# Rotated halves of q and k added by VectorE in PSUM, turns copied by ScalarE, and a preparation that keeps its products in PSUM

## The chip, the cores and the metric

The kernel runs on one core of one Trainium2 chip. The metric is the device time of one execution in microseconds (us). The five engines of the core are TensorE (PE), VectorE (DVE), ScalarE (ACT), GpSimd (POOL) and SyncE (SP, which only issues transfers here).

## The reference, cut to what matters

Two layers. Layer 0 is an LSTM-like recurrence with a lookup feed-forward part; the change leaves its work as it is. Layer 1 has two parts that matter here. The first is a gated delta rule with 16 heads of 8 features over 2 x 256 positions of 128 features:

```python
q, k, v = (dwconv_silu(hidden @ W.T, conv) for W, conv in ...)   # 4 taps
q, k = l2norm(q) * d ** -0.5, l2norm(k)        # x * rsqrt(sum(x*x) + 1e-6)
beta, g = sigmoid(hidden @ Wb.T), -exp(A_log) * softplus(hidden @ Wa.T + dt_bias)
def step(S, (qt, kt, vt, gt, bt)):
    S = S * exp(gt)
    dv = (vt - kt @ S) * bt
    S = S + outer(kt, dv)
    return S, qt @ S
```

The second is two layers of local attention (window 64, 8 heads of 64) with a feed-forward part:

```python
q, k, v = split(shift_token(x) @ wqkv)
q, k = l2norm(q) * qs, l2norm(k) * ks
q = q * cos * scale + rotate_half(q) * sin * scale
k = k * cos / scale + rotate_half(k) * sin / scale
x = x + softmax(8 * q @ k.T, masked to the window) @ v @ wo
h = layernorm(shift_token(x)) @ w1 + b1          # split into a, gate
x = x + (a * gelu(gate)) @ w2 + b2
```

## The kernel before

The program is a row of phases, each with a hand-written instruction stream for each engine and semaphores between them: layer 0 until about 660 us, `prepare_phase` until about 835 us, a short setup, `local_phase` until about 1709 us, and `finish_phase`.

`prepare_phase` makes what the delta rule needs for two positions at a time. It runs 8 groups (4 stretches c of 64 positions, two halves g). For a group, PE makes the three convolved projections (L933, four taps each) into one of two sets of PSUM banks. ACT applies silu, and SP sends the result out to memory and in again in another layout (`Y`). Then ACT squares k and q, VectorE adds the squares of each head (L1052) and ACT takes the root. VectorE inverts it, normalises K and q (L1058 and after it) and forms the pair products and sums `L`, `mi` and `m21`; POOL forms W, U and o in between. The last four operations of a group on VectorE (L1081 to L1084) multiply U by these sums and subtract them from q. All operands but the projections lie in SBUF. `keep` on SP stores the finished stretch.

`local_phase` works on 32 units (16 sequences in 2 layers), with one software-pipelined round for each value of t. In a round a unit u=t is projected, rotated and squared; v=t-1 is turned, scored and exponentiated; w=t-2 is weighed, projected back, normalised and sent through the hidden layer; x=t-3 is contracted and written. Beside it POOL runs the delta rule, four steps (`recur`) a round, with VectorE's `query` and `answer`.

The rotation of a unit's half i is `parts_of`: VectorE multiplies q and k, which PE left in the PSUM banks `q_ps` and `k_ps`, by one table into `c1` (512 wide, L1685) and the swapped halves by another into `c2` (256 wide, L1686 and L1687). The two parts are added in different places:

```python
pe.matmul(out, c1[:, i, at], m["ident"][:], start=True, stop=False)     # q: by TensorE, L1269
ins = pe.matmul(out, c2[:, i, at], m["ident"][:], start=False, stop=True)  # L1270
ch.link(pool.tensor_tensor(c1[:, i, INNER:], c1[:, i, INNER:], c2[:, i, INNER:], ALU.add))  # k: by POOL, L1596
```

Each of the four turns of a round (q and k of two halves) is then copied from PSUM to `qT` or `kT` by VectorE (`keep_qk`, L1655). The order of the calls in the `for t` loop at the end of each engine's block is the order in which that engine executes, and an engine waits where a call's semaphore is not yet there. ACT loads its table twice a round (L1520 ahead of the exponentials, and one ahead of the gelus).

## Time and profile before

| | |
|---|---|
| median of three runs | 1746.73 us (1743.39 to 1746.84) |
| the profiled execution's own time | 1750.27 us |
| its span in the trace | 1748.5 us |
| busy in the span: PE, DVE, ACT, POOL | 1485.4 (85%), 1396.6 (80%), 1106.2 (63%), 1087.6 (62%) us |

The span is the part of the execution that the trace covers. Busy time is the time in which an engine executed at least one instruction; waits are not in it. A stretch of the span can have another engine at its limit than the whole.

### The profile page before, as it was taken

The page shows a single profiled execution, that of the slowest core. Times are in us where ns is not written, and L with a number is a line of the kernel's source. Part 1 is how long each engine was busy: PE and PEld are TensorE (multiplying, and loading weights), DVE is VectorE, ACT ScalarE, POOL GpSimd, SP SyncE. Part 2 cuts the span into 40 slices and gives each one's busy share as a digit, 9 for nine tenths or more (in the row PEclk, how much of TensorE's full clock was granted, in tenths as well). Part 3 has the DMA queues.
Part 4 walks back from the last instruction along what each step waited for, and adds up shares of the span by engine and source line. Part 5 has one row for each costly group of instructions (what it writes and reads, how often), then busy time and mean ns, then how long its engine had stood idle before and what let it go on. Part 6 is the DMA issues. An engine that isn't in the chain of part 4 may idle for free. (4 is left out here: it accounts for less than half of the span.)

```text
span 1748.5 us, 32743 instructions
## 1 busy us (share of the span) xinstructions
PE 1485.4 (85%) x11081; PEld 1101.9 (63%) x11144; DVE 1396.6 (80%) x2637; ACT 1106.2 (63%) x3167; POOL 1087.6 (62%) x1524
## 2 busy tenths in 40 slices
...
GB/s 99 129 286 213 229 245 210 285 226 221 252 223 280 249 48 148 220 199 120 114 14 36 39 15 35 39 39 38 31 39 39 10 39 39 39 31 38 17 4 145
DMA packets 147820, 206.49 MB, mean 118 GB/s; under 512 B 67779, under 2 KB 100933, under 8 KB 147525
## 3 DMA queue, kind: packets, MB, share of 16 engines
...
q8 instruction: 89, 1.46, 0.3%
...
## 5 line engine op out<-in xcount | busy, mean ns | idle before, releaser
L304 POOL DMA_INDIRECT l_rows<-in_table,l_idx x256 | 291.0, 1137 | 206.7 <-issue 69.2
L592 ACT ACTIVATE l_rows<-l_rows,l_act 128x128 f32<-128x128 f32 x1024 | 306.2, 387 | 2.1
L450 PE MATMUL l_acc<-l_rows,ident 128*128 128x128 f32 x2048 | 259.0, 285 | 39.3 <-ACT l_rows L592 38.9
L450 PEld LDWEIGHTS l_acc<-l_rows,ident 128*128 128x128 f32 x2048 | 248.7, 200 | 52.6 <-ACT l_rows L592 46.2
L1457 ACT ACTIVATE lo_s_ps<-lo_s_ps,lo_nmx,lo_rn 128x128 f32<-128x128 f32 x512 | 223.6, 444 | 10.5 <-DVE lo_nmx L1698 9.5
L673 DVE TENSOR_TENSOR l_rows<-l_rows,xn_tok 128x2048 f32<-128x2048 f32 x64 | 155.5, 2430 | 57.9 <-DMA l_rows<-in_table,l_idx 57.9
L1576 POOL TENSOR_TENSOR lo_de_kS<-lo_de_S,lo_de_ops 128x384 f32<-128x384 f32 x128 | 139.4, 1089 | 23.2 <-DMA lo_de_ops<-scratch_ops 14.3
L674 DVE TENSOR_REDUCE l_dot<-l_rows 128x16 f32<-128x2048 f32 x64 | 146.3, 2286 | 2.2
L416 PE MATMUL l_S<-top_out,l_AT 128*128 128x144 f32 (+3 forms) x832 | 120.8, 293 | 7.1 <-ACT l_AT L583 7.1
L416 PEld LDWEIGHTS l_S<-top_out,l_AT 128*128 128x128 f32 (+2 forms) x832 | 108.9, 195 | 27.7 <-issue 15.3
L392 PE MATMUL l_log<-l_xT,top_in 128*128 128x512 f32 (+1 forms) x192 | 105.7, 635 | 11.8 <-ACT l_AT L583 9.7
L1596 POOL TENSOR_TENSOR lo_c<-lo_c 128x512 f32<-128x512 f32 x64 | 81.3, 1270 | 50.2 <-DVE lo_c L1687 49.5
L1457 ACT ACTIVATION_READ_ACCUMULATOR lo_s_ps<-lo_s_ps,lo_nmx,lo_rn 128x1 f32 x512 | 111.1, 217 | 0.0
L583 ACT ACTIVATE l_AT<-l_log,top_bias 128x512 f32<-128x512 f32 (+1 forms) x96 | 62.2, 680 | 69.3 <-PE l_log L408 60.1
L1582 POOL TENSOR_TENSOR lo_de_outer<-lo_de_dv,lo_de_ops 128x256 f32<-128x256 f32 x128 | 80.3, 627 | 10.0
L1341 PE MATMUL lo_h_ps<-lo_oT,wo 128*128 128x256 f32 x256 | 65.6, 400 | 21.6 <-ACT lo_oT L1471 21.6
L1696 DVE TENSOR_REDUCE lo_nmx<-lo_s_ps 128x4 f32<-128x512 f32 x128 | 81.5, 676 | 2.3 <-PE lo_s_ps L1292 2.3
L1241 PE MATMUL lo_q_ps<-wqkv,lo_hT 128*128 128x512 f32 x128 | 71.6, 642 | 11.8 <-DVE lo_c L1687 8.1
L1662 DVE TENSOR_REDUCE lo_ss<-lo_sq 128x16 f32<-128x1024 f32 x64 | 77.7, 1214 | 3.1 <-ACT lo_sq L1439 2.1
L1710 DVE TENSOR_TENSOR lo_prob<-lo_s_ps,lo_rsum 128x1024 f32<-128x1024 f32 x64 | 78.3, 1224 | 2.2
L1471 ACT COPY lo_oT<-lo_o_ps 128x512 f32<-128x512 f32 x64 | 38.2, 597 | 64.4 <-PE lo_o_ps L1331 64.4
L1578 POOL TENSOR_TENSOR lo_de_kS<-lo_de_kS 128x128 f32<-128x128 f32 x128 | 68.4, 534 | 10.0
...
## 6 DMA issues: line engine op xcount, KB each, us to landing
...
l_rows<-in_table,l_idx POOLq DMA_INDIRECT x256, 6.0
...
```

The lines of the kernel that those rows point to most:

```text
L304: pool.indirect_dma_start(rows[L][:, r % SLOTS, p, :], None, a[f"table{L}"], bass.IndirectOffsetOnAxis(ap=at[:, p:p + 1], axis=0)).then_in ...
L392: ins = pe.matmul(log_ps[n % 2][0:width_of(k), :], w["top_in"][:, at_of(k):at_of(k) + width_of(k)], xT[:, h % 3, :], start=True, stop=(d = ...
L416: mm = lambda out, q, j, c0, c1, start: pe.matmul(out, at(q, j), w["top_out"][0:width_of(q), q, c0:c1], start=start, stop=True, skip_group ...
L450: ins = pe.matmul(out, m["ident"][:], rows[L][:, r % SLOTS, p, (FAN + f) * D:(FAN + f + 1) * D], start=False, stop=(L == 5 and k == PICK - ...
L592: ins = act.activation(z, z, ACT.Copy, scale=actv[L][:, r % 2, k:k + 1])
L673: ch.link(dve.tensor_tensor(prod, prod, x, ALU.mult))
L674: ch.link(dve.tensor_reduce(four(dot[L][:]), prod, AX.X, ALU.add))
L1457: ins = act.activation(here, here, ACT.Exp, scale=rn[:, v % 2, j, 2 * k + e:2 * k + e + 1], bias=nmx[:, j, e, k:k + 1], accum_out=sums[:, ...
L1576: link(pool.tensor_tensor(kS[:], both, by_key(n, U0, 3), ALU.mult))
L1582: link(pool.tensor_tensor(outer[:], dv[:].rearrange("p (i g v) -> p i g v", g=2, v=HD).unsqueeze(4).broadcast_to([P, 2, 2, HD, HD]), by_ke ...
L1596: ch.link(pool.tensor_tensor(c1[:, i, INNER:], c1[:, i, INNER:], c2[:, i, INNER:], ALU.add))
L1696: ins = dve.tensor_reduce(nmx[:, j, e, :], s_ps[:, e, :].rearrange("p (k t) -> p k t", t=P), AX.X, ALU.max, negate=True)
```

## The change

In the local rounds VectorE adds the two rotated parts of q as of k: `cross` writes the swapped products to `c2`, `along` multiplies `q_ps` and `k_ps` in place in PSUM, and `add_parts` writes the sum to `c1`. A turn of q is then four transposes, as that of k was, and POOL keeps only the scaling of k. ACT makes the four copies of the turns. `normalise` is split from its reciprocal, and the four engines get new orders; VectorE ends its round with `output` and the second `normalise`, which stood early in the next round.

In the preparation K, q, the products, L, `mi`, `m21` and the inverse roots lie in PSUM while VectorE works on them, and ACT copies K and the sums to SBUF for POOL. The inverse root is made by ACT (a logarithm and two exponentials) and the sum of squares by one reduction. Three projection banks in place of six remain, so that PE waits for the silu of the group just before. ACT runs its silus two groups ahead, and SP's stores have other places. `norms(r)` in layer 0 is only a renaming.

The new orders of a round of the local phase (u, v, w, x as above; a number is the half or the part):

```
PE:   weigh(w,0) turn_qk(v,0,q) contract(x) project(u,0) turn_qk(v,0,k) turn_prob(w,1,0) turn_qk(v,1,q) scores(v,0) turn_prob(w,1,1)
      turn_qk(v,1,k) weigh(w,1) turn_out(x) out_proj(w) project(u,1) center(w) turn_prob(v,0,0) variance(w) scores(v,1) turn_prob(v,0,1) hidden(w,0..2)
ACT:  table; exps(w,1) keep_q(v,0) squares(u,0) keep_o(w,0) keep_k(v,0) keep_q(v,1) keep_v(u,0) keep_pT(w,1,0) keep_pT(w,1,1) keep_k(v,1) keep_o(w,1)
      exps(v,0) keep_out(x) squares(u,1) keep_v(u,1) square_c(w) keep_pT(v,0,0) root(w) o_roots(w) norm_roots(u) keep_pT(v,0,1) table; gelu(w,0..2)
DVE:  cross(u,0) along(u,0) maxima(v,0) add_parts(u,0) sums_of(u,0) query(v) residual(w) inverse(v,0) normalise(v,0) sums_of(u,1) floors(u) cross(u,1)
      normed(w) along(u,1) maxima(v,1) gate(w,0) o_normalise(w) gate(w,1) gate(w,2) add_parts(u,1) answer(v,0) output(w) answer(v,1) inverse(v,1) normalise(v,1)
POOL: recur x2, scale_k(u,0), recur x2, scale_k(u,1)
```

and the order of a group n of the preparation on ACT: `silu(n+2,0) keep_K(n) silu(n+2,1) squares(n+1) silu(n+2,2) keep_m(n) roots(n+1)`. Ahead of its loop ACT makes the silus of groups 0 and 1, the exponentials of the gates (that of e before that of be), `squares(0)` and `roots(0)`, and VectorE calls `sums(0)` ahead of its work on be. The diff, without these orders; of VectorE's group loop it shows the added side:

```diff
+L, mm = sb("L", [P, 2, NC]), sb("mm", [P, 2, CT + NC])
...
-bank = [ps(f"ps{k}") for k in range(8)]
+bank = [ps(f"ps{k}") for k in range(3)]
+K_ps, q_ps, tw_ps = ps("K"), ps("q"), ps("tw")
+z_ps = [ps(f"z{k}") for k in (0, 1)]
+rt_ps = z_ps[0][:, 0:2 * CT].rearrange("p (k t) -> p k t", k=2)
+th_ps = [z_ps[k][:, c0:c0 + HD * NC].rearrange("p (n d) -> p n d", d=HD) for k, c0 in ((1, 0), (0, 128))]
+mm_ps, L_ps = z_ps[1][:, 256:256 + CT + NC], z_ps[1][:, 384:384 + NC]
+mi_ps, m21_ps = mm_ps[:, 0:CT], mm_ps[:, CT:]
...
-        if j % 6 == 4 and j > 6:
-            keep(j // 6 - 1)
-    keep(T // CT - 1)
+        if j in (14, 20):
+            keep((j - 14) // 6)
+    for c in (T // CT - 2, T // CT - 1):
+        keep(c)
...
-            if n >= 2:
-                pe.wait_ge(silued.sem, silued.after(n - 2, k + 1))
+            if n:
+                pe.wait_ge(silued.sem, silued.after(n - 1, k + 1))
...
     def squares(n):
         if n:
-            act.wait_ge(rooted.sem, rooted.after(n - 1))
+            act.wait_ge(ss_ready.sem, ss_ready.after(n - 1))
         for k, x in enumerate("kq"):
             act.wait_ge(y_in[x][n % 2].sem, y_in[x][n % 2].after(n // 2))
-            ins = act.activation(sq[:, k], Y[x][:, n % 2], ACT.Square)
+            ins = act.activation(sq[:, k].rearrange("p t d -> p d t"), Y[x][:, n % 2], ACT.Square)
         ins.then_inc(squared.sem, 1)

     def roots(n):
         act.wait_ge(ss_ready.sem, ss_ready.after(n))
+        act.activation(lss[:], ss[:], ACT.Ln, bias=m["cols"][:, COLS["eps6"]:COLS["eps6"] + 1]).then_inc(logged.sem, 1)
+        act.wait_ge(logged.sem, logged.after(n))
         if n:
             act.wait_ge(Q_ready.sem, Q_ready.after(n - 1))
-        act.activation(rt[:], sq[:, :, 0, :], ACT.Sqrt, bias=m["cols"][:, COLS["eps6"]:COLS["eps6"] + 1]).then_inc(rooted.sem, 1)
-
-    for k in range(3):
-        silu(0, k)
+        act.activation(rt_ps[:, 0, :], lss[:, 0, :], ACT.Exp, scale=-0.5)
+        act.activation(rt_ps[:, 1, :], lss[:, 1, :], ACT.Exp, scale=-0.5, bias=lnhd[:]).then_inc(rooted.sem, 1)
+
+    def keep_K(n):
+        c, g = groups[n]
+        if c >= 2 and g == 0:
+            act.wait_ge(kept[c % 2].sem, kept[c % 2].after(c // 2 - 1))
+        act.wait_ge(K_ready.sem, K_ready.after(n))
+        act.copy(field(K0, c, g), K_ps[:].rearrange("p (n i d) -> p n i d", i=2, d=HD)).then_inc(K_kept.sem, 1)
+        act.copy(ops[:, c % 2, :, A0 + HD * g:A0 + HD * (g + 1)], one(times(aq, c, g)[:, :, 1])).then_inc(A_kept.sem, 1)
+
+    def keep_m(n):
+        if n >= 2:
+            act.wait_ge(pool_done.sem, pool_done.after(n - 2))
+        act.wait_ge(m_ready.sem, m_ready.after(n))
+        act.copy(mm[:, n % 2, :], mm_ps).then_inc(m_kept.sem, 1)
...
-        pool.wait_ge(K_ready.sem, K_ready.after(n))
+        pool.wait_ge(K_kept.sem, K_kept.after(n))
...
+    def sums(n):
+        dve.wait_ge(squared.sem, squared.after(n))
+        if n:
+            dve.wait_ge(logged.sem, logged.after(n - 1))
+        dve.tensor_reduce(ss[:], sq[:], AX.X, ALU.add).then_inc(ss_ready.sem, 1)
...
+    sums(0)
...
+        Kp, qp, tw = (t[:].rearrange("p (n i d) -> p n i d", i=2, d=HD) for t in (K_ps, q_ps, tw_ps))
         dve.wait_ge(rooted.sem, rooted.after(n))
+        dve.tensor_tensor(Kp.rearrange("p n i d -> p d n i"), by_d(Y["k"][:, b]), over_d(byt(rt_ps[:, 0, :])), ALU.mult).then_inc(K_ready.sem, 1)
+        dve.tensor_tensor(qp.rearrange("p n i d -> p d n i"), by_d(Y["q"][:, b]), over_d(byt(rt_ps[:, 1, :])), ALU.mult).then_inc(Q_ready.sem, 1)
+        dve.wait_ge(K_kept.sem, K_kept.after(n))
+        if n >= 2:
+            dve.wait_ge(pool_done.sem, pool_done.after(n - 2))
+        n1 = ch.mark(dve.tensor_tensor(th_ps[0], Kp[:, :, 1, :], K[:, :, 0, :], ALU.mult))
+        dve.wait_ge(Q_ready.sem, Q_ready.after(n))
+        n2 = ch.mark(dve.tensor_tensor(tw, qp, K, ALU.mult))
+        ch.wait(n1)
+        n3 = ch.mark(dve.tensor_reduce(L_ps, th_ps[0], AX.X, ALU.add))
+        n4 = ch.mark(dve.tensor_tensor(th_ps[1], qp[:, :, 1, :], K[:, :, 0, :], ALU.mult))
+        ch.wait(n3)
+        dve.tensor_tensor(L[:, b], L_ps, times(ab, c, g)[:, :, 1], ALU.mult).then_inc(L_ready.sem, 1)
+        ch.wait(n4)
+        n5 = ch.mark(dve.tensor_reduce(m21_ps, th_ps[1], AX.X, ALU.add))
+        ch.wait(n2)
+        n6 = ch.mark(dve.tensor_reduce(mi_ps.rearrange("p (n i) -> p n i", i=2), tw, AX.X, ALU.add))
+        ch.wait(n5)
+        dve.tensor_tensor(m21_ps, m21_ps, times(al, c, g)[:, :, 1], ALU.mult).then_inc(m_ready.sem, 1)
         if c >= 2 and g == 0:
             dve.wait_ge(kept[c % 2].sem, kept[c % 2].after(c // 2 - 1))
+        n7 = ch.mark(dve.tensor_tensor(q, qp, wide(times(aq, c, g)), ALU.mult))
+        if n + 1 < N:
+            sums(n + 1)
+        dve.wait_ge(U_ready.sem, U_ready.after(n))
+        dve.tensor_tensor(K[:, :, 0, :], Kp[:, :, 0, :], one(times(al, c, g)[:, :, 1]), ALU.mult)
+        ch.wait(n6)
+        dve.wait_ge(m_kept.sem, m_kept.after(n))
+        n8 = ch.mark(dve.tensor_tensor(tw, U, wide(byt(mi_ps)), ALU.mult))
         dve.wait_ge(m_ready.sem, m_ready.after(n))
+        n9 = ch.mark(dve.tensor_tensor(th_ps[0], U[:, :, 0, :], one(m21_ps), ALU.mult))
+        ch.wait(n8)
+        nA = ch.mark(dve.tensor_tensor(q, q, tw, ALU.subtract))
+        ch.wait(nA)
+        dve.tensor_tensor(q[:, :, 1, :], q[:, :, 1, :], th_ps[0], ALU.subtract).then_inc(dve_done.sem, 1)
         dve.wait_ge(dve_done.sem, dve_done.after(n))
...
-            pe.wait_ge(parts.sem, parts.after(v, i + 1))
+            pe.wait_ge(q_summed.sem, q_summed.after(v, i + 1))
...
         for k in range(NP):
             out, at = dst[:, k * P:(k + 1) * P], slice(w * INNER + k * P, w * INNER + (k + 1) * P)
-            if w:
-                ins = pe.transpose(out, c1[:, i, at], m["ident"][:])
-            else:
-                pe.matmul(out, c1[:, i, at], m["ident"][:], start=True, stop=False)
-                ins = pe.matmul(out, c2[:, i, at], m["ident"][:], start=False, stop=True)
+            ins = pe.transpose(out, c1[:, i, at], m["ident"][:])
...
     def scores(v, j):
         par = v % 2
-        pe.wait_ge(f2_kept.sem, f2_kept.after(v, 2 * j + 2))
+        pe.wait_ge(q_kept.sem, q_kept.after(v, j + 1))
+        pe.wait_ge(k_kept.sem, k_kept.after(v, j + 1))
...
+    def keep_k(v, i):
+        act.wait_ge(f2_full.sem, f2_full.after(v, 2 * i + 2))
+        if v >= 2:
+            act.wait_ge(s_full.sem, s_full.after(v - 2))
+        act.copy(kT[:, v % 2, :, i * P:(i + 1) * P], turn_bank("qk", 2 * i + 1)[:].rearrange("p (k t) -> p k t", t=P)).then_inc(k_kept.sem, 1)
+
+    def keep_q(v, i):
+        act.wait_ge(f2_full.sem, f2_full.after(v, 2 * i + 1))
+        if v >= 2:
+            act.wait_ge(s_full.sem, s_full.after(v - 2))
+        act.copy(qT[:, v % 2, :, i * P:(i + 1) * P], turn_bank("qk", 2 * i)[:].rearrange("p (k t) -> p k t", t=P)).then_inc(q_kept.sem, 1)
...
-    def rotate(u):
-        ch.begin(u)
-        recur(HB * u)
-        recur(HB * u + 1)
-        for i in (0, 1):
-            pool.wait_ge(parts.sem, parts.after(u, i + 1))
-            ch.link(pool.tensor_tensor(c1[:, i, INNER:], c1[:, i, INNER:], c2[:, i, INNER:], ALU.add))
-            if i == 0:
-                recur(HB * u + 2)
-                recur(HB * u + 3)
-                pool.wait_ge(rn_ready.sem, rn_ready.after(u))
-            z = c1[:, i, INNER:].rearrange("p (h j) -> p h j", j=DH)
-            pool.tensor_tensor(z, z, rn[:, u % 2, i, HEADS:].unsqueeze(2).broadcast_to([P, HEADS, DH]), ALU.mult).then_inc(rot_ready.sem, 1)
-            pool.wait_ge(rot_ready.sem, rot_ready.after(u, i + 1))
-
-    for u in range(U):
-        rotate(u)
+    def scale_k(u, i):
+        pool.wait_ge(parts.sem, parts.after(u, i + 1))
+        pool.wait_ge(rn_ready.sem, rn_ready.after(u))
+        z = c1[:, i, INNER:].rearrange("p (h j) -> p h j", j=DH)
+        pool.tensor_tensor(z, z, rn[:, u % 2, i, HEADS:].unsqueeze(2).broadcast_to([P, HEADS, DH]), ALU.mult).then_inc(rot_ready.sem, 1)
+        pool.wait_ge(rot_ready.sem, rot_ready.after(u, i + 1))
+
...
-    def keep_qk(v, i, w):
-        dve.wait_ge(f2_full.sem, f2_full.after(v, 2 * i + w + 1))
-        if v >= 2:
-            dve.wait_ge(s_full.sem, s_full.after(v - 2))
-        dst = kT if w else qT
-        dve.tensor_copy(dst[:, v % 2, :, i * P:(i + 1) * P], turn_bank("qk", 2 * i + w)[:].rearrange("p (k t) -> p k t", t=P)).then_inc(f2_kept.sem, 1)
...
-    def parts_of(u, i):
+    heads = lambda ap: ap.rearrange("p (h j) -> p h j", j=DH)
+    both, H2 = ((0, q_ps), (1, k_ps)), DH // 2
+    rot = lambda u, i, a, c, j0, j1: m["tab"][:, u // B, a, c, i, j0:j1].unsqueeze(1).broadcast_to([P, HEADS, j1 - j0])
+
+    def cross(u, i):
         n = 2 * u + i
-        if u:
-            dve.wait_ge(f2_full.sem, f2_full.after(u - 1, 2 * i + 2))
-        tab = m["tab"]
         dve.wait_ge(sq_ready.sem, n + 1)
-        for a, src in ((0, q_ps), (1, k_ps)):
-            pj = src[:].rearrange("p (h j) -> p h j", j=DH)
+        if n:
+            dve.wait_ge(parts.sem, n)
+        for a, src in both:
+            d2 = heads(c2[:, a * INNER:(a + 1) * INNER])
+            dve.tensor_tensor(d2[:, :, 0:H2], heads(src[:])[:, :, H2:DH], rot(u, i, a, 1, 0, H2), ALU.mult)
+            dve.tensor_tensor(d2[:, :, H2:DH], heads(src[:])[:, :, 0:H2], rot(u, i, a, 1, H2, DH), ALU.mult).then_inc(crossed.sem, 1)
+
+    def along(u, i):
+        for a, src in both:
+            dve.wait_ge(crossed.sem, crossed.after(u, 2 * i + a + 1))
+            dve.tensor_tensor(heads(src[:]), heads(src[:]), rot(u, i, a, 0, 0, DH), ALU.mult).then_inc(rotated.sem, 1)
+
+    def add_parts(u, i):
+        for a, src, done in ((0, q_ps, q_summed), (1, k_ps, parts)):
             w = slice(a * INNER, (a + 1) * INNER)
-            d1 = c1[:, i, w].rearrange("p (h j) -> p h j", j=DH)
-            d2 = c2[:, i, w].rearrange("p (h j) -> p h j", j=DH)
-            tb = lambda c, j0, j1: tab[:, u // B, a, c, i, j0:j1].unsqueeze(1).broadcast_to([P, HEADS, j1 - j0])
-            H2 = DH // 2
-            dve.tensor_tensor(d1, pj, tb(0, 0, DH), ALU.mult)
-            dve.tensor_tensor(d2[:, :, 0:H2], pj[:, :, H2:DH], tb(1, 0, H2), ALU.mult)
-            ins = dve.tensor_tensor(d2[:, :, H2:DH], pj[:, :, 0:H2], tb(1, H2, DH), ALU.mult)
-        ins.then_inc(parts.sem, 1)
+            dve.wait_ge(rotated.sem, rotated.after(u, 2 * i + a + 1))
+            if u:
+                dve.wait_ge(f2_full.sem, f2_full.after(u - 1, 2 * i + a + 1))
+            dve.tensor_tensor(c1[:, i, w], src[:], c2[:, w], ALU.add).then_inc(done.sem, 1)
...
+    def inverse(v, j):
+        if v:
+            dve.wait_ge(pn_ready.sem, pn_ready.after(v - 1, j + 1))
+        dve.wait_ge(prob_ready.sem, prob_ready.after(v, 2 * j + 2))
+        dve.reciprocal(rsum[:, j, :], sums[:, j, :]).then_inc(rsum_ready.sem, 1)
+
     def normalise(v, j):
-        if j == 0:
-            chp.begin(v)
-        else:
-            chp.unit, chp.n = v, 1
-        dve.wait_ge(prob_ready.sem, prob_ready.after(v, 2 * j + 2))
-        chp.link(dve.reciprocal(rsum[:, j, :], sums[:, j, :]))
+        dve.wait_ge(rsum_ready.sem, rsum_ready.after(v, j + 1))
```

## Rows read from the trace of the kernel before

**Rows 1.** Windows: start:end, us, busy (x instructions) of PE, PEld, DVE, ACT, POOL; PEclk; DMA share; GB/s

```profile
704.00:835.00 131.00, 58.47 (x116) 23.73 (x114) 122.80 (x177) 39.23 (x55) 78.46 (x72) 0.74 0.58 179
922.00:1655.00 733.00, 708.11 (x6235) 525.23 (x6292) 660.37 (x1221) 557.54 (x1638) 597.22 (x1048) 1.00 0.14 33
```

**Rows 2.** Timeline of PE, local rounds: start us, us, engine, line, operation, xcount [idle before]

```profile
921.94 0.44 PE L1328 MATMUL lo_o_ps<-lo_pT,lo_V 128*64 128x128 f32 x4
...
1303.66 0.39 PE L1269 MATMUL lo_ft_ps<-ident,lo_c 128*128 128x128 f32 x2
...
1305.45 1.46 PE L1375 MATMUL lo_h_ps<-lo_gg,w 128*128 128x256 f32 x6
1306.75 0.60 PE L1267 MATMUL lo_ft_ps<-ident,lo_c 128*128 128x128 f32 x4
1307.18 0.39 PE L1269 MATMUL lo_o_ps<-ident,lo_c 128*128 128x128 f32 x2
...
1310.69 0.38 PE L1279 MATMUL lo_s_ps<-mask,ident 128*128 128x512 bf16 x1
...
1312.03 0.34 PE L1331 MATMUL lo_o_ps<-lo_pT,lo_VE 128*64 128x64 f32 x4
...
1313.91 1.99 PE L1341 MATMUL lo_h_ps<-lo_oT,wo 128*128 128x256 f32 x8 [0.68 <-ACT lo_oT L1471]
...
1652.26 1.03 PE L1369 MATMUL lo_h_ps<-lo_hn,w 128*128 128x256 f32 x4
...
1654.95 0.44 PE L1328 MATMUL lo_o_ps<-lo_pT,lo_V 128*64 128x128 f32 x4
```

**Rows 3.** Timeline of DVE, one local round

```profile
1309.17 0.69 DVE L1655 COPY lo_qT<-lo_o_ps 128x512 f32<-128x512 f32 x1 [0.48 <-PE lo_o_ps L1270]
1309.78 0.68 DVE L1685 TENSOR_TENSOR lo_c<-lo_q_ps,tab 128x512 f32<-128x512 f32 x1
1310.38 0.41 DVE L1686 TENSOR_TENSOR lo_c<-lo_q_ps,tab 128x256 f32<-128x256 f32 x1
1310.71 0.41 DVE L1687 TENSOR_TENSOR lo_c<-lo_q_ps,tab 128x256 f32<-128x256 f32 x1
...
1317.97 0.20 DVE L1706 RECIPROCAL lo_rsum<-lo_sums 128x8 f32<-128x8 f32 x1
...
1319.34 1.21 DVE L1662 TENSOR_REDUCE lo_ss<-lo_sq 128x16 f32<-128x1024 f32 x1
```

**Rows 4.** Timeline of ACT, one local round

```profile
1300.58 1.28 ACT L1520 ACT_TABLE_LOAD   x1
...
1305.38 0.61 ACT L1471 COPY lo_oT<-lo_o_ps 128x512 f32<-128x512 f32 x1
```

**Rows 5.** Timeline of DVE, preparation: three groups of it

```profile
721.39 1.15 DVE L1052 TENSOR_TENSOR pr_sq<-pr_sq 128x512 f32<-128x512 f32 x2
...
724.33 1.04 DVE L1058 TENSOR_TENSOR pr_ops<-pr_Yk,pr_rt 128x512 f32<-128x512 f32 x1
...
735.86 1.38 DVE L1083 TENSOR_TENSOR pr_t<-pr_ops,pr_m 128x256 f32<-128x256 f32 x1
...
819.35 1.15 DVE L1052 TENSOR_TENSOR pr_sq<-pr_sq 128x512 f32<-128x512 f32 x2
...
833.78 0.42 DVE L1083 TENSOR_TENSOR pr_t<-pr_ops,pr_m 128x256 f32<-128x256 f32 x1
```

**Rows 6.** Timeline of PE, preparation: two of a group's three projections

```profile
671.05 3.70 PE L933 MATMUL pr_ps<-xT_pad,pr_wq 128*128 128x512 f32 x8
674.59 3.60 PE L933 MATMUL pr_ps<-xT_pad,pr_wk 128*128 128x512 f32 x8
```

**Rows 7.** Timeline of PE: the same scores after a long wait and in a full round

```profile
890.83 0.65 PE L1313 MATMUL lo_ft_ps<-ident,lo_prob 128*128 128x128 f32 x4 [4.11 <-DVE lo_prob L1710]
...
891.84 1.75 PE L1292 MATMUL lo_s_ps<-lo_kT,lo_qT 64*64 64x128 f32 x32
...
1320.93 1.10 PE L1292 MATMUL lo_s_ps<-lo_kT,lo_qT 64*64 64x128 f32 x32
```

More of the change, by code:

```diff
@@ L1380, in turn_out @@
                 if x + 2 < U:
[L1381 removed]
+                    pe.wait_ge(k_kept.sem, k_kept.after(x + 2))
                 for i in (0, 1):
@@ L1419, in _ @@
-                if lw:
-                    variance(w)
-                if lv:
-                    scores(v, 1)
-                    turn_prob(v, 0, 1)
-                if lw:
-                    hidden(w, 0)
-                    hidden(w, 1)
-                    hidden(w, 2)
+                if on(t - 2):
+                    weigh(t - 2, 0)
+                if on(t - 1):
+                    turn_qk(t - 1, 0, 0)
+                if on(t - 3):
+                    contract(t - 3)
+                if on(t):
+                    project(t, 0)
@@ new lines, in _ @@
+                if on(t - 1):
+                    turn_qk(t - 1, 0, 1)
+                if on(t - 2):
+                    turn_prob(t - 2, 1, 0)
+                if on(t - 1):
+                    turn_qk(t - 1, 1, 0)
+                    scores(t - 1, 0)
+                if on(t - 2):
+                    turn_prob(t - 2, 1, 1)
+                if on(t - 1):
+                    turn_qk(t - 1, 1, 1)
+                if on(t - 2):
+                    weigh(t - 2, 1)
+                if on(t - 3) and t - 3 >= B:
+                    turn_out(t - 3)
@@ new lines, in _ @@
+                if on(t - 2):
+                    out_proj(t - 2)
+                if on(t):
+                    project(t, 1)
+                if on(t - 2):
+                    center(t - 2)
+                if on(t - 1):
+                    turn_prob(t - 1, 0, 0)
+                if on(t - 2):
+                    variance(t - 2)
+                if on(t - 1):
+                    scores(t - 1, 1)
+                    turn_prob(t - 1, 0, 1)
+                if on(t - 2):
+                    hidden(t - 2, 0)
+                    hidden(t - 2, 1)
+                    hidden(t - 2, 2)
@@ new lines, in _ @@
+                if on(t):
+                    keep_v(t, 0)
+                if on(t - 2):
+                    keep_pT(t - 2, 1, 0)
+                    keep_pT(t - 2, 1, 1)
+                if on(t - 1):
+                    keep_k(t - 1, 1)
+                if on(t - 2):
+                    keep_o(t - 2, 1)
+                if on(t - 1):
+                    exps(t - 1, 0)
+                if on(t - 3) and t - 3 >= B:
+                    keep_out(t - 3)
+                if on(t):
+                    squares(t, 1)
+                    keep_v(t, 1)
@@ new lines, in _ @@
+                if on(t - 2):
+                    square_c(t - 2)
+                if on(t - 1):
+                    keep_pT(t - 1, 0, 0)
+                if on(t - 2):
+                    root(t - 2)
+                    o_roots(t - 2)
+                if on(t):
+                    norm_roots(t)
+                if on(t - 1):
+                    keep_pT(t - 1, 0, 1)
+                if on(t - 2):
+                    gelu(t - 2, 0)
+                    gelu(t - 2, 1)
+                    gelu(t - 2, 2)
```

265 lines of the change are left out of this document (94 added, 171 removed).

## Prediction

> **What bounds the kernel now.** I read the page's busy shares first; over the whole span PE leads, but the change touches two stretches only, so the windows of these two come next, then the timelines of the engines inside them. The two stretches have different limits [rows 1].
>
> The local rounds. Each round begins with L1328. Thirty of these starts are in the window, from 921.94 to 1654.95, so a round takes 733.0 / 29 = 25.28 us [rows 2]. Busy time per round (the windows row by 29): PE 24.4, DVE 22.8, POOL 20.6, ACT 19.2 [rows 1]. PE fills the round, at a granted clock of 1.00; its only real gap that recurs is 0.68 ahead of the output projection, behind a copy of ACT [rows 2]. VectorE is close behind. So a microsecond taken from PE counts until VectorE, or a chain across engines, becomes the limit, at most 2.5 us lower.
>
> The preparation. Between 704 and 835 us VectorE is busy for 122.8 of 131.0 us, POOL for 78.5, PE for 58.5, ACT for 39.2 [rows 1]. A group takes (819.35 - 721.39) / 6 = 16.33 us, by the starts of its first add, six groups apart [rows 5]. VectorE is the limit. It is also slower than its work: the 256-wide product L1083, both operands in SBUF, takes 1.38 us while POOL works and 0.42 in the last group, when POOL is done. In the local rounds, with POOL busy for four fifths of the time, the 256-wide products that read PSUM and one SBUF operand keep to 0.41 [rows 3]. So what lengthens it seems to be two SBUF operands beside a working POOL.
>
> **Local rounds, part by part.** PE: a q turn lasts from 1303.66 to 1305.45, 1.79 us; a k turn of four transposes 0.43 [rows 2]. Two q turns a round become like k's: 2 x (1.79 - 0.43) = 2.72 less, so 21.7 of work are left. VectorE loses four copies at 0.61 each and gains four adds of 512, which I take at the 0.60 of a 512-wide product that reads PSUM (start to start) [rows 3]: together nothing, and its 22.8 stay. Products of `cross` and `along` are those it did before; `along` writes into PSUM, which no row of VectorE here shows. Its bounds are 0.60 (the same product into SBUF) and 1.04 (the strided 512-wide product of the preparation [rows 5]); in shape it is the first, so I take 0.60. ACT gains four copies at 0.61 [rows 4], and has 19.2 + 2.4 = 21.7 at most. POOL loses its adds and falls below 20.6. Both have room. Three engines now lie at 21.7 to 22.8, so what decides is the order.
>
> I walked the new order for the chain that returns to itself. It starts at the end of the second normalise (unit w). Works in order: turn of the probabilities 0.43 (four transposes, as a k turn), q turn 0.43, scores 1.34 (1310.69 to 1312.03), second turn of probabilities 0.43, ACT's copy 0.61, weighing 0.78 (two blocks of four, 0.44 and 0.34), copy 0.61, eight exponentials 3.52 (from 1300.58 + 1.28 to 1305.38): 8.15 us [rows 2, 4]. Then VectorE, in order: reciprocal and normalise 1.37, sums 1.21, floors 0.2 (as the small reciprocal), four cross products at 0.33 start to start, the layer norm's product 0.41: 4.51 us [rows 3]. Then PE's hidden layer 2.69 (1652.26 to 1654.95), the last gelu at the price of a 256-wide operation, about 0.43, the table load 1.28, the exponentials 3.52, reciprocal and normalise 1.37: 9.29 us. The works sum to 21.95; for eight hand-overs between engines I add 0.2 each, an estimate from the output projection's wait, 0.68 behind a copy of 0.61, taken high. That is 23.55. VectorE's own floor is 22.8, and 0.75 us of waits gives the same. So I take 23.55 us for a round, and 29 rounds save 1.73 x 29 = 50 us. For the ramps at both ends I add nothing.
>
> Waits added by the new order: the second normalise ends VectorE's round, and behind it wait only the next round's rotations, whose projection PE makes while ACT's exponentials run; if ACT's squares, which the rotation also waits for, come late, VectorE has that wait of 0.75 in hand. `output` stands late too; its reader, turn and next layer's load, have a round. PE's `project(u,1)` waits for both adds of `add_parts(u,0)`, which come just after the maxima, a third of a round ahead of it. The turn copies on ACT stand behind the exponentials; ACT's room of 1.8 us covers that, and each copy that fell on the chain would cost 0.61.
>
> The bounds: 22.8 a round (nothing waits) saves 72; with the four `along` products at 1.04 VectorE needs 24.6 and 29 rounds save 20.
>
> **Preparation, part by part.** VectorE's group from the nearest rows [rows 3, 5], start to start: the two strided normalisations 0.9 each (between 0.60 and 1.04), five 512-wide operations at 0.60 to 0.69 (3.1, a reduction included), seven 256-wide at 0.33 to 0.41 (2.4, two reductions included), two small ones 0.3 together, and the sum of squares, 1.21 as the local reduction of the same width. That is 8.8 instead of 15.4 (122.8 / 8). ACT gets the two exponentials, a logarithm, three copies and their tables: 39.2 / 8 = 4.9, plus 3 x 0.6 for wide work and one to two loads of 1.28 [rows 4], 8 to 9 us. It stays off the limit.
>
> So another engine sets the pace. POOL has 78.5 / 8 = 9.8 a group, a little less if VectorE contends less. PE's three projections need 3 x 3.54 = 10.6 (671.05 to 674.59) [rows 6], and with one bank set it can no longer run two groups ahead; two groups are made before the loop's second starts, six come in it. I take 6 x 10.6 + 2 x 9.8 = 83 us in place of 131.0: 48 less. Lower bound: VectorE's 8.8 x 8 = 70, saving 61. Upper bound: the transfers. The window's DMA share is 0.58 of 131.0, so 76 us of transfers at full use [rows 1]; at four fifths of it 95 us, saving 36. The loads and gates before the loop give about 1 us, since be's exponential no longer stands ahead of e's.
>
> A rule of the Trainium skill speaks against this part: "VectorE: DVE Perf Modes", in its section on the TRN2 errata, gives VectorE a fixed 58 cycles from SBUF and 120 from PSUM. At 0.96 GHz that is 65 ns more for each instruction that now reads PSUM; for some 16 a group over 8 groups it would be 8 us, and the sum 8 higher. The trace shows 0.41 from PSUM beside 0.42 from SBUF for 256 elements [rows 3, 5], so I leave it out.
>
> **Sum.** 1750.3 (the profiled execution) - 50 - 48 - 1 = 1651. The median of the runs is 3.5 below the profiled execution, so I predict 1648.
>
> **The rivals.** (1) VectorE's writes in place into PSUM cost 1.04: a local round takes 24.6, the saving there is 20 and not 50, the time 1678. Against it: plain unit-stride operands. (2) The preparation is bound by its transfers, at 95 us, 12 more than forecast: 1660. For it: the DMA share of 0.58 with VectorE in the way. (3) The new order stalls and a round keeps its 25.28, as with exponentials of ACT late by four copies: 1747 - 49 = 1698. (4) Slower: TensorE falls to the lower of its two clock levels. After a wait of 4.11 us the 32 scores took 1.75 us, in a full round 1.10 [rows 7], 1.59 times. With 21.7 of work in 23.55 PE has gaps of 1.8 a round in place of under 1. If all its work took 1.59 times, a round would be 34.5; half of it, 28.1, which gives 1648 + 29 x 4.55 = 1780. The change loses from the point where a round passes 25.28 + 49 / 29 = 27.0 us, that is 24% more PE work, 40% of it at the lower level. Against it: the 0.68 gap of each round now leaves the clock at 1.00. That a part does nothing can't be: the second matmul of every q turn is gone from the program.
>
> **How the numbers follow.** The forecast holds with 0.62 (its own range 1626 to 1666: a round between 22.8 and 24.15), rival 1 with 0.12, 2 with 0.12, 3 with 0.08, 4 with 0.06. The best bounds give 1747 - 72 - 61 - 1 = 1613; rivals 1 and 2 together 1690. The range 1613 to 1700 takes all in but the fourth and the tails of the third. A difference of 0.2% is about what a measurement of this kernel can tell from no change. Faster 0.92, same 0.02, slower 0.06: all cases but the fourth are faster by more than 1%, and a mild case of the fourth is the "same".
>
> **What would show it.** Local: starts of L1328's successor 23.55 apart, q turns of 0.43, PE busy 21.7 of it and VectorE about 97% busy; `along` at 0.6 and not 1.04; the clock still 1.00. Preparation: a group near 10.4 us, VectorE busy under 9, the product with U at 0.42 with POOL working, and PE or POOL without gaps. Wrong if PE's clock falls, if ACT's copies leave the exponentials waiting, or if the DMA share of the loop is near 0.8 with every engine idle behind it.

## The result, and the profile after

The changed kernel takes 1660.3 us (median of 8 runs, 1655.5 to 1662.1); before, beside it, 1746.8 (8 runs). The ratio is 0.950, with a 95% interval from 0.949 to 0.952. The forecast was 1648. Of the 12 us between them some 8 are the local rounds, as the profile will show; the rest is mostly that the profiled execution after stands 1.5 us below its median, where that of before stood 3.5 above.

The windows of the changed kernel, in the columns of [rows 1]: the group loop of the preparation, thirty local rounds.

```profile
700.00:785.00 85.00, 55.18 (x121) 23.51 (x120) 64.06 (x135) 60.91 (x96) 58.10 (x70) 0.83 0.87 270
862.00:1584.00 722.00, 663.97 (x5724) 459.75 (x5782) 658.83 (x1253) 642.62 (x1814) 535.04 (x1011) 1.00 0.15 34
```

In the loop VectorE's busy time fell from 122.8 to 64.1 us and POOL's from 78.5 to 58.1, and the DMA share rose from 0.58 to 0.87. In the rounds, per round of 24.0 us, PE is busy for 22.1, VectorE for 22.0, ACT for 21.4, POOL for 17.8; the clock stays at 1.00. No engine fills the round.

VectorE's timeline, with the ends of the loop, one full local round and the ends of thirty:

```profile
699.77 0.69 DVE L1098 TENSOR_TENSOR pr_K<-pr_Yk,pr_z 128x512 f32<-128x512 f32 x1
...
722.66 1.22 DVE L1061 TENSOR_REDUCE pr_ss<-pr_sq 128x128 f32<-128x1024 f32 x1 [8.90 <-ACT pr_sq L965]
...
784.49 0.42 DVE L1132 TENSOR_TENSOR pr_qt<-pr_qt,pr_z 128x256 f32<-128x256 f32 x1
...
862.78 1.22 DVE L1776 TENSOR_TENSOR lo_prob<-lo_s_ps,lo_rsum 128x1024 f32<-128x1024 f32 x1
...
1188.82 1.22 DVE L1776 TENSOR_TENSOR lo_prob<-lo_s_ps,lo_rsum 128x1024 f32<-128x1024 f32 x1
...
1191.31 0.69 DVE L1745 TENSOR_TENSOR lo_q_ps<-lo_q_ps,tab 128x512 f32<-128x512 f32 x1
...
1199.38 0.20 DVE L1769 RECIPROCAL lo_rsum<-lo_sums 128x8 f32<-128x8 f32 x1 [0.55 <-ACT lo_s_ps L1505]
...
1203.42 0.47 DVE L1786 SCALAR_TENSOR_TENSOR lo_hn<-lo_h_ps,cols,lo_rstd 128x256 f32<-128x256 f32 x1
...
1212.62 0.20 DVE L1769 RECIPROCAL lo_rsum<-lo_sums 128x8 f32<-128x8 f32 x1 [0.56 <-ACT lo_s_ps L1505]
1212.86 1.23 DVE L1776 TENSOR_TENSOR lo_prob<-lo_s_ps,lo_rsum 128x1024 f32<-128x1024 f32 x1
...
1584.16 1.22 DVE L1776 TENSOR_TENSOR lo_prob<-lo_s_ps,lo_rsum 128x1024 f32<-128x1024 f32 x1
```

Thirty rounds take 1584.16 - 862.78 = 721.4, 24.05 each; the typical one 24.03. The loop ends 85.1 us after its first product. The gain by stretches, from the two profiled executions (91.5 us together): the loop's start comes 4 us earlier (1.9 of it because layer 0, whose work the change leaves as it is, ended earlier: PE's first work of the preparation starts between 659 and 667 us in the runs), the loop is 45 us shorter, from the first product of the local phase's normalise to the last it is 755.9 us in place of 794.9 (39 less in 31 rounds), and of the two ends of the local phase one is 1 longer and one 4 shorter.

The waits of the changed kernel between 700 and 800 us (engine, tile, line and releaser: us in total, times, longest us):

```profile
ACT pr_sq L965 <- DMA pr_Yk<-scratch_k: 16.2, 3, 9.5
...
DVE pr_ss L1061 <- ACT pr_sq L965: 14.0, 3, 8.9
...
PE pr_ps L943 <- ACT pr_stage_v L958: 5.2, 1, 5.2
```

VectorE is idle for 21 of the loop's 85 us, and 14 of them are these three waits: ACT's squares wait for the transfers of Y, and VectorE's sums wait for ACT. So the transfers seem to hold the loop; `late_first` below tests it.

### The profile page after: what moved, and what is told of

Same layout as the page of the kernel before. It is cut to its first block and busy times, and to the rows that moved or that the text cites. A ratio compares the mean times of both kernels' runs of the same rounds, so it can differ in the third digit from the quotient of the medians.

```text
span 1657.0 us, 31487 instructions
## 1 busy us (share of the span) xinstructions
PE 1405.9 (85%) x10313; PEld 1013.9 (61%) x10376; DVE 1321.6 (80%) x2597; ACT 1204.5 (73%) x3342; POOL 988.5 (60%) x1461
## 5 line engine op out<-in xcount | busy, mean ns | idle before, releaser
L451 PE MATMUL l_acc<-l_rows,ident 128*128 128x128 f32 x2048 | 263.2, 290 | 39.1 <-ACT l_rows L593 38.9
L451 PEld LDWEIGHTS l_acc<-l_rows,ident 128*128 128x128 f32 x2048 | 254.7, 204 | 50.6 <-ACT l_rows L593 44.2
L1641 POOL TENSOR_TENSOR lo_de_kS<-lo_de_S,lo_de_ops 128x384 f32<-128x384 f32 x128 | 128.5, 1004 | 14.6 <-DMA lo_de_ops<-scratch_ops 4.6
L1659 POOL TENSOR_TENSOR lo_c<-lo_c,lo_rn 128x512 f32<-128x512 f32 x64 | 66.7, 1043 | 110.1 <-ACT lo_rn L1554 107.6
L1643 POOL TENSOR_TENSOR lo_de_kS<-lo_de_kS 128x128 f32<-128x128 f32 x128 | 73.5, 574 | 10.0
L1318 PE MATMUL lo_ft_ps<-ident,lo_c 128*128 128x128 f32 x384 | 59.4, 277 | 19.7 <-DVE lo_gg L1793 13.1
```

Source lines behind the costliest of these rows:

```text
L451: ins = pe.matmul(out, m["ident"][:], rows[L][:, r % SLOTS, p, (FAN + f) * D:(FAN + f + 1) * D], start=False, stop=(L == 5 and k == PICK - ...
L1641: link(pool.tensor_tensor(kS[:], both, by_key(n, U0, 3), ALU.mult))
```

## The experiments

The times are medians of four runs; each stands beside the kernel before on the same chip.

**The two parts alone.** Before, with the changed `local_phase` or the changed `prepare_phase` put in whole.

> The local rounds of the change with the preparation of before. Theory (the two parts add up): in the traces the rounds are 39 us shorter, their end 4 and their beginning 1 longer, so 42 us less than before, 1705, and the round stays at 24.03. Rival (the parts depend on each other, as through where the clock stands when the rounds begin): the round is not 24.03, or the two parts alone sum to something other than 86 us.

> The preparation of the change with the local rounds of before. Theory: the loop of the preparation starts 4 us earlier and is 46 us shorter, so about 48 to 50 us less than before, 1697 to 1699, and the local round stays at 25.2. Rival: less than 45, because what follows the loop (weights, first rounds) waits for transfers that are still under way.

Measured: 1708.5 us (0.978, from 0.975 to 0.981) and 1701.1 us (0.974, 0.971 to 0.977), beside 1747.3. That is 39 and 46 us less, 85 together, where both gave 86: the parts add up, though each alone is 2 to 4 us short of what I expected. The round is 24.04 in the first and 25.14 to 25.35 in the second, as in the kernels they come from.

**The preparation's operands in SBUF again.**

```diff
-        K_ps, q_ps, tw_ps = ps("K"), ps("q"), ps("tw")
+        K_ps, q_ps, tw_ps = (x[:].rearrange("p a t -> p (a t)") for x in (u, w_, p))
+        zs = [x[:].rearrange("p a t -> p (a t)") for x in (zt, e)]
...
-        rt_ps = z_ps[0][:, 0:2 * CT].rearrange("p (k t) -> p k t", k=2)
+        rt_ps = zs[0][:, 0:2 * CT].rearrange("p (k t) -> p k t", k=2)
```

(and the same for `th_ps`, `mm_ps` and `L_ps`; the tiles taken are those of the gates, which are read no more.)

> The changed kernel, but K, q, the products, sums and roots of the preparation's groups lie in SBUF again; order, copies and ScalarE's root stay. Theory (two SBUF operands of VectorE beside a working POOL lengthen both): the products take up to 1.4 us for 256 wide and 1.0 to 2 for 512 wide in place of 0.42 and 0.69, the loop goes from 85 to 105 to 125 us, the time to 1680 to 1700. Rival (the saving came from the order, the one reduction and ScalarE's root): products stay near 0.42 and 0.69, or lengthen only in the shade of the transfers: 1660, within 5 us.

Measured: 1681.7 us, 21 more than the change (0.962, 0.959 to 0.965). The window of its loop, VectorE's timeline in it, and POOL's around the first of these:

```profile
705.00:810.50 105.50, 55.50 (x121) 22.49 (x120) 102.99 (x135) 63.03 (x96) 71.60 (x72) 0.80 0.68 218
```

```profile
707.86 1.25 DVE L1104 TENSOR_TENSOR pr_e<-pr_u,pr_ops 128x256 f32<-128x256 f32 x1
709.03 0.68 DVE L1106 TENSOR_TENSOR pr_p<-pr_w_,pr_ops 128x512 f32<-128x512 f32 x1
...
714.14 1.55 DVE L1127 TENSOR_TENSOR pr_p<-pr_ops,pr_e 128x512 f32<-128x512 f32 x1
...
716.38 1.20 DVE L1131 TENSOR_TENSOR pr_qt<-pr_qt,pr_p 128x512 f32<-128x512 f32 x1
```

```profile
707.15 1.67 POOL L1041 TENSOR_TENSOR pr_ops<-pr_ops,pr_abm 128x512 f32<-128x512 f32 x1
710.61 0.63 POOL L1043 TENSOR_TENSOR pr_t<-pr_ops,pr_L 128x256 f32<-128x256 f32 x1 [1.79 <-DVE pr_L L1111]
```

The same instructions in the same order need 103 us of VectorE in place of 64, and 71.6 of POOL in place of 58.1. The loop is VectorE's again, at 105 us. So the place of the operands is worth 20 us of the loop's 45, and order, root and the one reduction, which no run separates, the other 25. SBUF by itself is not the cause: while POOL waits, from 708.8 to 710.6, the 512-wide product at 709.03 takes 0.68, what it takes from PSUM in the changed kernel (0.69). In the Trainium skill, "SBUF — State Buffer", section "Who interferes with whom", a VectorE instruction with both inputs in SBUF contends with a GpSimd instruction that reads SBUF, and outside the two-port modes one with at most one input there does not; the trace agrees, with 1.25 us where POOL works, beside 0.43 for the same product of K in the changed kernel.

**The local adds with two SBUF operands.**

```diff
 def along(u, i):
...
+        if u:
+            dve.wait_ge(f2_full.sem, f2_full.after(u - 1, 2 * i + a + 1))
-        dve.tensor_tensor(heads(src[:]), heads(src[:]), rot(u, i, a, 0, 0, DH), ALU.mult)
+        dve.tensor_tensor(heads(c1[:, i, a * INNER:(a + 1) * INNER]), heads(src[:]), rot(u, i, a, 0, 0, DH), ALU.mult)
...
-        dve.tensor_tensor(c1[:, i, w], src[:], c2[:, w], ALU.add)
+        dve.tensor_tensor(c1[:, i, w], c1[:, i, w], c2[:, w], ALU.add)
```

> The changed kernel, but the local rotation's products go to SBUF and not in place into PSUM, so that the four adds of a round read two SBUF operands. Theory (two SBUF operands contend with POOL): an add takes 1.0 to 1.4 us in place of 0.69; VectorE gets 1.3 to 2.8 us more a round, of which its 1.5 us of waits hide a part, so the round is 24.3 to 25.5 and the time 1668 to 1705. Rival (no contention here): adds stay at 0.69 and the time at 1660. It also tells whether writing in place into PSUM costs VectorE anything: then the products get shorter than 0.69.

Measured: 1661.1 us (0.951, 0.948 to 0.953), the change's time; the round is 24.04. VectorE's groups of this kernel (busy, mean ns), then those of the changed kernel, then POOL's in the two:

```profile
L1753 DVE TENSOR_TENSOR lo_c<-lo_c 128x512 f32<-128x512 f32 x128 | 85.9, 710 | 0.0
L1747 DVE TENSOR_TENSOR lo_c<-lo_q_ps,tab 128x512 f32<-128x512 f32 x64 | 43.4, 678 | 0.0
```

```profile
L1745 DVE TENSOR_TENSOR lo_q_ps<-lo_q_ps,tab 128x512 f32<-128x512 f32 x64 | 44.0, 688 | 0.0
...
L1753 DVE TENSOR_TENSOR lo_c<-lo_q_ps,lo_c 128x512 f32<-128x512 f32 x64 | 43.6, 681 | 0.0
```

```profile
L1647 POOL TENSOR_TENSOR lo_de_outer<-lo_de_dv,lo_de_ops 128x256 f32<-128x256 f32 x128 | 119.5, 934 | 10.0
```

```profile
L1647 POOL TENSOR_TENSOR lo_de_outer<-lo_de_dv,lo_de_ops 128x256 f32<-128x256 f32 x128 | 80.2, 626 | 10.0
```

Two things follow. Writing in place into PSUM costs 10 ns (688 against 678), so rival 1 is out. And the contention is there, but here POOL pays most of it (626 to 934 ns for this product, 1.9 us a round in all), with slack enough to hide it; the adds pay 30 ns, and VectorE 0.5 us a round in all. The theory, 1.0 to 1.4 us for an add, was wrong on who pays: in the preparation VectorE pays 39 us and POOL 13.5, here POOL nearly all, and the price counts only where the paying engine sets the pace.

**Turn copies by VectorE; q's sum by TensorE.** The first moves `keep_q` and `keep_k` into VectorE's order (one ahead of `cross(u,0)`, two behind it, one behind the maxima). The second, in short (`along` then writes q's product to `c1`, and each half has its own `c2`):

```diff
-                    ins = pe.transpose(out, c1[:, i, at], m["ident"][:])
+                    if w:
+                        ins = pe.transpose(out, c1[:, i, at], m["ident"][:])
+                    else:
+                        pe.matmul(out, c1[:, i, at], m["ident"][:], start=True, stop=False)
+                        ins = pe.matmul(out, c2[:, i, at], m["ident"][:], start=False, stop=True)
...
-                for a, src, done in ((0, q_ps, q_summed), (1, k_ps, parts)):
+                for a, src, done in ((1, k_ps, parts),):
```

> The changed kernel, with the four copies of the q and k turns of a round by VectorE again, in the new order. Theory (VectorE has 22.5 us of work a round and 1.5 us of waits, ScalarE some slack): VectorE gets 4 x 0.61 = 2.4 us more, so the round is at least 24.9, more likely 25.5, and the time 1688 to 1710. Rival (the cycle through ScalarE's exponentials and gelus sets the round, and it gets shorter without four copies): the round stays within 0.3 of 24.03.

> The changed kernel, with the two parts of q added by TensorE again (eight matmuls in a q turn), VectorE adding k alone, in the new order. TensorE gets 2.72 us more a round, VectorE 1.2 less. Theory (TensorE has room, but one q turn lies on the cycle that sets the round): 0.43 becomes 1.79 on the cycle and TensorE has 24.1 of work, so the round is 24.9 to 25.4 and the time 1685 to 1702. Rival (VectorE sets the round): it falls by up to 1.2, to 22.8 to 23.5, and the time to 1625 to 1645.

Measured: 1715.8 us (0.982, 0.978 to 0.985), a round of 25.67; and 1728.8 us (0.989, 0.985 to 0.993), a round of 26.29, which is more than before. PE's longest wait in a round of the first, and 25 rounds of the second as a window:

```profile
1114.69 0.63 PE L1318 MATMUL lo_ft_ps<-ident,lo_c 128*128 128x128 f32 x4 [1.82 <-DVE lo_qT L1746]
```

```profile
967.27:1624.95 657.68, 622.58 (x5427) 455.51 (x5426) 541.75 (x1000) 539.79 (x1514) 447.32 (x850) 1.00 0.14 32
```

With the copies on VectorE, PE waits 1.82 us for one that stands behind the normalise. With q's sum on PE, PE is busy for 622.6 of 657.7 us, 24.9 a round, and four short waits of PE make up the other 1.4; I had left too little for these gaps. So the new order alone is no gain: with PE's old work it is 1.1 us a round slower than the old order. The 2.7 us off PE are what pays, and moving the copies to ACT is what lets VectorE take the adds.

**The delta rule's read-out left out.**

```diff
-  ins = dve.tensor_tensor(qS[:, i].rearrange("p (a v k) -> p a v k", v=HD, k=HD), states, q, ALU.mult)
+  ins = dve.tensor_tensor(qS[:, i].rearrange("p (a v k) -> p a v k", v=HD, k=HD)[:, 0:1], states[:, 0:1], q[:, 0:1], ALU.mult)
```

> The changed kernel with fifteen sixteenths of VectorE's two products of the delta rule's read-out (`query`, 1.93 us a round) left out, so that the delta rule's output is wrong and VectorE has about 1.7 us less of work a round. Theory (the round is a cycle of hand-overs through TensorE, ScalarE and VectorE, on which these products don't lie; VectorE waits 0.55 for the exponentials right behind them): VectorE's wait grows by as much, the round stays within 0.2 of 24.03 and the time within 7 us of 1660. Rival (VectorE, 92% busy, sets the round): the round falls to 22.3 to 22.6 and the time to 1605 to 1620.

Measured: 1660.8 us (0.951, 0.949 to 0.952), a round of 24.05. VectorE's two instructions take 0.75 in place of 1.93 us, and the next one waits longer:

```profile
1203.81 0.75 DVE L1686 TENSOR_TENSOR lo_de_qS<-lo_de_S,lo_de_qo 128x64 f32<-128x64 f32 x2
1205.26 0.42 DVE L1781 TENSOR_TENSOR lo_y<-xT_pad,lo_h_ps 128x256 f32<-128x256 f32 x1 [0.71 <-PE lo_h_ps L1390]
```

1.2 us less of VectorE's work a round changed nothing. VectorE's sum is not what sets the round.

**Edits to the cycle itself.** `exps_split` puts two exponentials ahead of `keep_o(w,1)`; `table_hidden` puts the table load ahead of `keep_pT(v,0,1)` and `hidden(w,0)` ahead of `turn_prob(v,0,1)`; the third has both, a split `project(u,1)` and the early weights of below.

```diff
 # ScalarE, exps_split
+                    exps(t - 1, 0, range(2))
                     keep_o(t - 2, 1)
-                    exps(t - 1, 0)
+                    exps(t - 1, 0, range(2, 8))
 # ScalarE, table_hidden
+                    act.preload_act_table_set("gelu_and_others")
                     keep_pT(t - 1, 0, 1)
```

> The changed kernel, with the first two of the eight exponentials of unit v's first half ahead of ScalarE's copy of the weighed values (`keep_o(w,1)`), in whose wait of 0.80 us they fit. Theory (the round is a cycle of hand-overs with two branches that meet at the layer norm's product: the exponentials and VectorE behind them, and the output projection, centre, variance and root; in the trace the root is ready at 1203.36 and VectorE takes it at 1203.42): the first branch gets 0.8 shorter, the second not, so the round falls by less than 0.2 and the time to 1655 to 1660. Rival (only the first branch counts): 0.8 a round, 25 us, 1635.

> The changed kernel, with the table load for the gelus ahead of the last copy of turned probabilities and the first part of the hidden layer ahead of the turn that this copy waits for. Theory (the part of the cycle from the layer norm's product to the next exponentials, where the hidden layer waits 0.4 us and the first gelu waits for its table load): 0.3 to 0.6 less a round, so 23.4 to 23.75 and 1641 to 1651. Rival (VectorE's own order sets the round): 24.03 and 1660.

> Both of these edits, with the centring ahead of the projection of v, the variance and root ahead of a turn and a copy, and the local weights loaded at the start of the preparation. Theory (both branches of the cycle get 0.8 shorter, its end 0.3 to 0.6): a round of 22.7 to 23.2, near VectorE's 22.1 of work, 26 to 41 us less, and 10 less in the preparation: 1609 to 1624. Rival (VectorE or TensorE bind before): a round of 23.4 to 24.03, 1631 to 1650.

Measured: 1666.2 us (0.954, 0.952 to 0.956), 1668.2 (0.954, 0.952 to 0.956) and 1668.1 (0.954, 0.953 to 0.956); rounds of 24.18, 24.26 and 24.55. All three are slower than the change, so my reckoning of what each would free was wrong. A typical round of `exps_split`, VectorE and PE, then one of `table_hidden`:

```profile
1093.24 1.23 DVE L1781 TENSOR_TENSOR lo_prob<-lo_s_ps,lo_rsum 128x1024 f32<-128x1024 f32 x1
...
1103.17 0.20 DVE L1774 RECIPROCAL lo_rsum<-lo_sums 128x8 f32<-128x8 f32 x1
...
1105.21 1.22 DVE L1723 TENSOR_REDUCE lo_ss<-lo_sq 128x16 f32<-128x1024 f32 x1 [0.58 <-ACT lo_sq L1487]
```

```profile
1100.34 1.99 PE L1390 MATMUL lo_h_ps<-lo_oT,wo 128*128 128x256 f32 x8 [0.81 <-ACT lo_oT L1522]
```

```profile
1192.51 1.23 DVE L1780 TENSOR_TENSOR lo_prob<-lo_s_ps,lo_rsum 128x1024 f32<-128x1024 f32 x1
```

```profile
1207.64 1.13 PE L1418 MATMUL lo_h_ps<-lo_hn,w 128*128 128x256 f32 x4
...
1209.91 1.07 PE L1418 MATMUL lo_ft_ps<-lo_hn,w 128*85 128x256 f32 x4
```

```profile
1211.01 0.47 ACT L1565 ACTIVATE lo_gg<-lo_ft_ps,b_local 85x256 f32<-85x256 f32 x1 [0.43 <-PE lo_ft_ps L1418]
```

In `exps_split` the copy `keep_o` came 0.1 later, so the output projection did (a wait of 0.81 for 0.68), and behind it the projection of u, its squares and VectorE's sums: 0.58 of waiting where there was none. From the end of the normalise (1094.47) to the reciprocal it is 8.70 us in place of 9.34, and yet the round is 0.15 longer, about what the output projection is late. So of the two branches the one through the output projection was the longer. In `table_hidden` the first part of the hidden layer begins 13.90 us after the end of the normalise (1193.74), in place of 14.25; but the turn now stands between it and the rest, the last part begins at 16.17 in place of 15.98, and the last gelu waits 0.43. What the two edits show is that branches of nearly equal length close the round; an edit that shortens one lengthens another. The third was not taken apart.

**When the local weights load.**

```diff
+            for k in m["late"]:                       # late_first: at the start of SP's stream
+                sp.dma_start(m[k][:], a[k]).then_inc(late.sem, 16)
             sp.wait_ge(z_kept.sem, z_kept.after(NG - 1))
...
-                if j == 6:
-                    for k in m["late"]:
-                        sp.dma_start(m[k][:], a[k]).then_inc(late.sem, 16)
+                if 8 <= j < 8 + len(m["late"]):       # late_spread, in its place
+                    k = m["late"][j - 8]
+                    sp.dma_start(m[k][:], a[k]).then_inc(late.sem, 16)
```

> The changed kernel, with the loads of the local weights (4 MB) issued at the very start of the preparation and not after the sixth of its transfers. Theory (the groups wait for transfers: ScalarE's squares for 16 us, VectorE behind them for 14): the long wait of 9 us in the second group goes, the loop falls from 85 to 75 to 79 us, of which up to 5 us come back before it, as the gates' transfers queue behind the weights: time 1650 to 1658. Rival (another engine takes over): the loop stays within 2 us of 85.

> The changed kernel, with the loads of the local weights issued one at a time, one after each step of the transfers from the ninth on. Theory (a burst of 4 MB delays the group's loads): the 9 us wait goes; the transfers of the loop are as many, 76 us at full use, so the loop falls to 78 to 82 and the time to 1653 to 1657. Rival (the sum of the transfers binds, not the burst): the waits only move to later groups and the loop stays at 85.

Measured: 1650.3 us (0.944, 0.941 to 0.948) and 1656.0 us (0.948, 0.944 to 0.952). The loop of `late_first` and its waits:

```profile
699.60:774.10 74.50, 51.85 (x121) 22.46 (x120) 64.19 (x135) 61.41 (x96) 58.33 (x70) 0.88 0.84 247
```

```profile
ACT pr_sq L964 <- DMA pr_Yk<-scratch_k: 5.1, 2, 3.1
...
DVE pr_ss L1060 <- ACT pr_sq L964: 3.5, 2, 2.0
```

The loop is 74.5 us instead of 85.1, VectorE busy for 86% of it, and the start of the loop did not move (699.60). So the transfers held the changed loop, and `late_first` is the fastest version here, about 10 us below the change; with `late_spread` the loop takes 80.7 us. So of the 10.6 us that the loop gains, spreading the same loads gives 4.4, and keeping them out of it the other 6.2: the burst and the sum of the transfers both count.

## Why the prediction was nearly right

**PE's work, the adds, the copies.** q turns became four transposes, PE fell from 24.4 to 22.1 a round (21.7 forecast), VectorE stayed (22.8 to 22.0), ACT rose to 21.4 (21.7). Adds take 0.68 and `along` 0.69, 0.60 from start to start, as assumed. VectorE is 91% busy, not 97%. `q_by_tensor` and `copies_by_vector` show both moves are needed.

**The local chain.** Forecast 23.55, measured 24.03. By its three legs: from the end of the normalise (1190.04) to the reciprocal (1199.38) 9.34, forecast 8.15 and 1.0 for hand-overs; from there to the end of the layer norm's product (1203.89) 4.51, as forecast; from there to the end of the next normalise (1214.09) 10.20, forecast 9.29 and 0.6. The first leg is 0.19 too small, with errors both ways: the weighing takes 1.20 (eight blocks of four, of which I had counted two, 0.78), and a hand-over 0.04 to 0.10 in place of 0.2. The third leg is too small by 0.31, and there PE comes by a branch that I had not walked. From the output projection at 1195.80 it goes through the projection of u, the centre, the variance and `scores(v,1)` without another wait that the trace shows, and then takes `turn_prob(v,0,1)`, which stands ahead of the hidden layer. So the hidden layer begins 0.40 after its operand, and gelu, table load and exponentials follow it without a gap:

```profile
1193.92 0.34 PE L1380 MATMUL lo_o_ps<-lo_pT,lo_VE 128*64 128x64 f32 x4 [0.24 <-ACT lo_pT L1513]
...
1194.79 0.33 PE L1380 MATMUL lo_o_ps<-lo_pT,lo_V 128*64 128x64 f32 x4
1195.80 1.99 PE L1390 MATMUL lo_h_ps<-lo_oT,wo 128*128 128x256 f32 x8 [0.68 <-ACT lo_oT L1519]
...
1202.77 1.10 PE L1341 MATMUL lo_s_ps<-lo_kT,lo_qT 64*64 64x128 f32 x32
1203.80 0.66 PE L1362 MATMUL lo_ft_ps<-ident,lo_prob 128*128 128x128 f32 x4
1204.29 1.03 PE L1418 MATMUL lo_h_ps<-lo_hn,w 128*128 128x256 f32 x4
...
1206.98 0.77 PE L1377 MATMUL lo_o_ps<-lo_pT,lo_V 128*64 128x128 f32 x10
```

```profile
1207.12 0.46 ACT L1563 ACTIVATE lo_gg<-lo_ft_ps,b_local 85x256 f32<-85x256 f32 x1
1207.60 1.28 ACT L1578 ACT_TABLE_LOAD   x1
1208.89 0.43 ACT L1505 ACTIVATE lo_s_ps<-lo_s_ps,lo_nmx,lo_rn 128x128 f32<-128x128 f32 x1
```

0.48 us over the 29 rounds that I counted is 14 of the 50 us forecast; there are 31, which gave 2.5 back, and the ends of the phase, which I put at nothing, 3. That the chain and not VectorE's sum sets the round, which the prediction left open since both gave the same, `query_out` shows. At the hidden layer the branch through the output projection ends last, by 0.40, of which the turn is 0.49: without it the two branches would be within 0.1 of each other, and `exps_split` and `table_hidden` fit that. Why the third edit makes 24.55 stays open.

**The preparation.** Time right (85 for 83 us), limit wrong, so the agreement is luck. VectorE's group is 8.0 us (8.8 forecast). I had named PE, at 10.6 a group with six groups inside the loop, as the pace. Its first and its last projection:

```profile
668.89 3.70 PE L943 MATMUL pr_ps<-xT_pad,pr_wq 128*128 128x512 f32 x8
...
757.17 3.60 PE L943 MATMUL pr_ps<-xT_pad,pr_wv 128*128 128x512 f32 x8
```

A group takes PE 10.3 us, but three are done when the loop begins, and PE is through at 760.8, 24 us before the loop ends, although it waits 5.2 us for a silu in one place. The transfers hold the loop, the second rival, and less hard than it said: 85 and not 95 us. `late_first` shows it. Of the sign that the prediction named for being wrong half was there: a DMA share past 0.8, but VectorE still busy for three quarters of the loop. Before the burst was taken out the window moved at 0.87 of full DMA use, better than the four fifths I allowed. The loop's start, forecast 1 us earlier, came 4 earlier, 1.9 of it by layer 0.

**Rivals.** In-place writes: out, by 10 ns. Stalls of the new order that keep 25.28: out as the change stands, true with one of its two moves undone. The clock: 1.00 in all local windows, although PE's idle share grew from 3% to 8%. The rule on PSUM reads that would have added 8 us, the one of "VectorE: DVE Perf Modes" in the Trainium skill, section "The TRN2 errata", is not seen: 412 to 420 ns for 256 wide from PSUM, 0.42 us from SBUF [rows 5].
